# Attention's query, key and value products from float32 to split float32r, with row normalisation shared between VectorE and ScalarE

## The diff under test

In the attention's first stage the float32 products become three float32r products each: high weights with high rows, the rest of the weights with high rows, high weights with the rest of the rows. ScalarE writes the high parts of the weights (once) and of the transposed rows (the copy out of PSUM that was there), VectorE subtracts to get the rests. From the second chunk on ScalarE, and no longer VectorE, normalises the rows, as scale and bias of an activation; statistics of later rows are taken one tile at a time between VectorE's other work. The query and key weights have a load semaphore of their own. The pieces for the first maxima are read back without waiting for the stores of values, and the last row placement is issued by ScalarE's queue.

In the memory stage ScalarE normalises every other tile, X arrives in five loads (the first quarter halved), and two idle products follow the last transposes. In the experts' stage the split of the down weights ends one step earlier.

```diff
-        SPLIT_REST = {FOUND - 1: range(0, 1), FOUND: range(1, 3), FOUND + 1: range(3, 5), FOUND + 2: range(5, 8),
-                      FOUND + 3: range(8, 10), FOUND + 4: range(10, 12)}
+        SPLIT_REST = {FOUND - 1: range(0, 1), FOUND: range(1, 3), FOUND + 1: range(3, 6), FOUND + 2: range(6, 9),
+                      FOUND + 3: range(9, 12)}
...
+            def normalise(t):
+                act.wait_ge(scale_ready, t // TB + 1)
+                nc.scalar.activation(xn[t % ROUND][:, :], X[:, t, :], ACT.Identity, bias=shift[:, t:t + 1], scale=rstd[:, t:t + 1]).then_inc(n_ready[1], 1)
...
                     chunks_out(b, i)
+                    if i % 2 and b * TB + i + ROUND < NT:
+                        normalise(b * TB + i + ROUND)
...
                 for i in range(TB):
-                    normalise(b * TB + i)
+                    if i % 2 == 0:
+                        normalise(b * TB + i)
...
+            keep_running(nc, psG[1], ones, 2)
             pe.wait_ge(xT_ready, NT)
...
                 if c == 1:
                     for v in range(2):
                         sp.wait_ge(parts_stored[v], STORES)
+                    for n in range(LOADS - 1):
+                        load_one(sp, a, 0, 0, n, qk_d, v_d)
+                if c == BESIDE:
+                    for v in range(2):
                         sp.wait_ge(v_stored[v], 16 * CT)
-                    load_group(sp, a, 0, 0, qk_d, v_d)
+                    load_one(sp, a, 0, 0, LOADS - 1, qk_d, v_d)
...
+            def rows(c, some):
+                if some.start == 0:
+                    act.wait_ge(scale_ready, 1 if c == 1 else c // 2 + 1)
+                    act.wait_ge(T_done, c)
+                for j in range(some.start, some.stop):
+                    t = c * CT + j
+                    nc.scalar.activation(xn[j][:, :], X[:, t, :], ACT.Identity, bias=shift[:, t:t + 1], scale=rstd[:, t:t + 1]).then_inc(n_ready, 1)
+
+            def weights_high(i):
+                raw, high_part, _ = weights(i)
+                nc.scalar.copy(high_part, raw).then_inc(w_high, 1)
...
                 for m in range(NM):
                     high(c, m)
...
+                    if c + 1 < NCH and m in (1, 2):
+                        rows(c + 1, slice(2 * (m - 1), 2 * m))
...
+            def rows_rest(c):
+                for k in range(KD):
+                    dve.wait_ge(xT_ready, c * KD + k + 1)
+                    nc.vector.tensor_tensor(xT_rest[c % 2][:, k, :], psT[k][:, :], xT[c % 2][:, k, :], ALU.subtract).then_inc(xT_split, 1)
...
                 for j in range(CT):
+                    if c + 1 < NCH and j == CT - 1:
+                        rows_rest(c + 1)
                     dve.wait_ge(v_done, c * CT + j + 1)
...
-                        last = nc.tensor.matmul(psQ[m % 2][:, :], wqk[:, k, m * P:(m + 1) * P], xT[u][:, k, :],
-                                                start=(k == 0), stop=(k == KD - 1))
+                        nc.tensor.matmul(psQ[m % 2][:, :], wqk_high[:, k, m * P:(m + 1) * P], xT[u][:, k, :], start=(k == 0), stop=False)
+                    for k in range(KD):
+                        nc.tensor.matmul(psQ[m % 2][:, :], wqk_rest[:, k, m * P:(m + 1) * P], xT[u][:, k, :], start=False, stop=False)
+                    for k in range(KD):
+                        last = nc.tensor.matmul(psQ[m % 2][:, :], wqk_high[:, k, m * P:(m + 1) * P], xT_rest[u][:, k, :],
+                                                start=False, stop=(k == KD - 1))
...
-                        last = nc.tensor.matmul(psV[j % 2][:, 0:D], xT[u][:, k, j * P:(j + 1) * P], wv[:, k, :],
-                                                start=(k == 0), stop=(k == KD - 1))
+                        nc.tensor.matmul(psV[j % 2][:, 0:D], xT[u][:, k, tokens], wv_high[:, k, :], start=(k == 0), stop=False)
+                    for k in range(KD):
+                        nc.tensor.matmul(psV[j % 2][:, 0:D], xT[u][:, k, tokens], wv_rest[:, k, :], start=False, stop=False)
+                    for k in range(KD):
+                        last = nc.tensor.matmul(psV[j % 2][:, 0:D], xT_rest[u][:, k, tokens], wv_high[:, k, :], start=False, stop=(k == KD - 1))
```

More of the change, by code:

```diff
@@ L1030, in memory_phase @@
         ss_done = sem("ss_done"); nrm_done = sem("nrm_done"); meanw_done = sem("meanw_done")
-        n_ready = sem("n_ready"); T_done = sem("T_done"); xT_ready = sem("xT_ready"); ident_beside = sem("ident_beside")
+        n_ready = [sem(f"n_ready{u}") for u in range(2)]; scale_ready = sem("scale_ready"); T_done = sem("T_done"); xT_ready = sem("xT_ready"); ident_beside = sem("ident_beside")
         xc_ready = sem("xc_ready"); sig_ready = sem("sig_ready"); ea_ready = sem("ea_ready")
@@ L1109, in _ @@
             norms(0)
+            for t in range(1, ROUND, 2):
+                normalise(t)
             for b in range(B):
@@ L1721, in qkv_phase, with in_work @@
         xn = [sb(f"xn{j}", [P, D]) for j in range(CT)]
-        xT = [sb(f"xT{u}", [P, KD, CW]) for u in range(2)]
-        mv = sb("mv", [P, NT, 2]); rstd = sb("rstd", [P, NT]); eps = sb("eps", [P, 1])
+        xT = [sb(f"xT{u}", [P, KD, CW], F32R) for u in range(2)]
+        mv = sb("mv", [P, NT, 2]); rstd = sb("rstd", [P, NT]); eps = sb("eps", [P, 1]); shift = sb("shift", [P, NT])
         NM = 2 * KD
+        spare = [0]
+        def in_work(name, shape):
+            at = spare[0]
+            spare[0] += shape[1] * shape[2]
+            return nc.alloc_sbuf_tensor_at(f"{tag}_{name}", shape, F32R, offset=work_at + 4 * at)
+        xT_rest = [in_work(f"xT_rest{u}", [P, KD, CW]) for u in range(2)]
+        wqk_high = in_work("wqk_high", [P, KD, NM * P]); wv_high = in_work("wv_high", [P, KD, D])
         parts = [[sb(f"parts{u}{m}", [P, 3, CW], BF16) for m in range(NM)] for u in range(2)]
@@ L1746, in qkv_phase, with weights @@
         PER = -(-len(early) // ((NCH - BESIDE) * MAX_AT))
+        def weights(i):
+            if i < KD:
+                return wqk[:, i, :], wqk_high[:, i, :], wqk_rest[:, i, :]
+            return [w[:, :, :].rearrange("p k c -> p (k c)") for w in (wv, wv_high, wv_rest)]
         def early_maxima(c, i):
@@ L1824, in _ @@
             rows_out(0)
+            act.wait_ge(*wqk_loaded)
+            for i in range(KD):
+                weights_high(i)
             deviations(1, slice(CT, 2 * CT))
@@ L1831, in _ @@
                     high(c, m)
+                    if m == 0 and 0 < c <= LATER:
+                        deviations(1 + c, later(c - 1))
                     if m:
                         middle(c, m - 1)
+                    if c == 0 and m == 1:
+                        weights_high(KD)
+                    if c + 1 < NCH and m in (1, 2):
+                        rows(c + 1, slice(2 * (m - 1), 2 * m))
                 middle(c, NM - 1)
-                if c < LATER:
-                    deviations(2 + c, later(c))
                 if c == NCH - 1:
@@ L1853, in reciprocals, with scales, statistics, first_rows @@
                 dve.drain()
-            def statistics_of(some):
-                for t in range(some.start, some.stop):
-                    nc.vector.bn_stats(stats[:, t, :], X[:, t, :])
[L1858 to L1864, removed]
-                                            ALU.subtract, ALU.mult).then_inc(n_ready, 1)
+            def scales(i, some):
+                reciprocals(i, some)
+                nc.vector.scalar_tensor_tensor(shift[:, some], mv[:, some, 0], -1.0, rstd[:, some], ALU.mult, ALU.mult).then_inc(scale_ready, 1)
+            def statistics(c, i):
+                if c < LATER:
+                    t = later(c).start + i
+                    nc.vector.bn_stats(stats[:, t, :], X[:, t, :])
+            def first_rows():
+                for t in range(CT):
+                    nc.vector.tensor_scalar(xn[t][:, :], X[:, t, :], mv[:, t, 0:1], rstd[:, t:t + 1],
+                                            ALU.subtract, ALU.mult).then_inc(n_ready, 1)
+            def rows_rest(c):
+                for k in range(KD):
+                    dve.wait_ge(xT_ready, c * KD + k + 1)
+                    nc.vector.tensor_tensor(xT_rest[c % 2][:, k, :], psT[k][:, :], xT[c % 2][:, k, :], ALU.subtract).then_inc(xT_split, 1)
+            def weights_rest(i):
+                raw, high_part, left = weights(i)
+                dve.wait_ge(w_high, i + 1)
+                nc.vector.tensor_tensor(left, raw, high_part, ALU.subtract).then_inc(w_rest, 1)
             def maxima(c, i):
@@ L1873, in _ @@
             reciprocals(0, slice(0, CT))
-            rows(0)
+            first_rows()
             spreads(slice(CT, 2 * CT))
@@ L1878, in _ @@
                     nc.vector.memset(vt[u][j][:, :, HD:VC], 1.0)
+            rows_rest(0)
+            for i in range(KD):
+                weights_rest(i)
+            scales(1, slice(CT, 2 * CT))
             dve.wait_ge(*weights_loaded)
-            reciprocals(1, slice(CT, 2 * CT))
             for c in range(NCH):
```

(50 more changed lines are left out.)

30 lines of the change are left out of this document (17 added, 13 removed).

## The program it belongs to

```python
x = x + memory(_layernorm(x))
x = x + experts(_layernorm(x))
x = x + attention(_layernorm(x), Wqkv, bqkv, Wo, bo)
x = x + experts(_layernorm(x))

def attention(x, Wqkv, bqkv, Wo, bo):            # x: 4096 rows of 256 (4 x 1024); used as 8 x 512
    B, N, D_MODEL, H = (4, 512, 256, 16)         # N follows x
    qkv = x @ Wqkv.T + bqkv
    q, k, v = split(heads(qkv))
    attn = softmax(q @ k.T / sqrt(16))
    return merge(attn @ v) @ Wo.T + bo
```

## Where the time went without the edit

| what | value |
| --- | --- |
| time, median of 3 runs (lowest, highest) | 1984.2 us (1974.34, 1987.49) |
| the profiled execution's own time; its span | 1984.86 us; 1983.1 us |
| TensorE busy over the span; VectorE; ScalarE | 1879.7 us (95%); 1362.8 us (69%); 1140.0 us (57%) |
| 0 to 20 us (memory, head): TensorE, VectorE, ScalarE busy | 6.84, 13.14, 5.74 us |
| 20 to 45 us (memory, rows): TensorE, VectorE, ScalarE busy | 19.45, 21.21, 12.73 us |
| 660 to 680 us (attention, first chunk): TensorE, VectorE, ScalarE busy | 15.48, 11.31, 7.71 us |
| 700 to 720 us (attention, third chunk): TensorE, VectorE, ScalarE busy | 16.82, 14.96, 8.59 us |
| 760 to 780 us (attention, with maxima): TensorE, VectorE, ScalarE busy | 18.59, 15.88, 5.86 us |
| first weight products of the scores' own stage | shortly after 803 us |

### Profiler output for the unedited kernel

The page is one execution under the profiler, slowest core; times in us unless marked ns, Lnnn a source line. Parts: engine busy times, 40 slices in busy tenths (PEclk is TensorE's granted clock), DMA queues, the critical chain, the costliest instruction groups (busy, mean ns, idle before and its releaser), DMA issues. The chain is left out here.

```text
span 1983.1 us, 51467 instructions
## 1 busy us (share of the span) xinstructions
PE 1879.7 (95%) x19710; PEld 1431.4 (72%) x19710; DVE 1362.8 (69%) x2749; ACT 1140.0 (57%) x2304; POOL 404.0 (20%) x490
## 2 busy tenths in 40 slices
PE   6999899999999789899999999999998999999997
PEld 4677688999999443465555555555546888999996
DVE  7555678544446677899999999999934677444446
ACT  3211254444443333798889989998994534444442
POOL 1122100455551232100000000000000001555540
PEclk9999999999999999999999999999999799999999
DMA  7000021122225465421221111111005211222227
GB/s 298 1 0 0 30 80 28 59 78 78 78 78 200 123 165 142 104 49 41 54 51 48 46 41 41 40 46 35 3 3 203 85 42 28 77 77 77 77 81 273
DMA packets 85626, 151.74 MB, mean 77 GB/s; under 512 B 35860, under 2 KB 67988, under 8 KB 79060
## 3 DMA queue, kind: packets, MB, share of 16 engines
q1 hardware_dynamic: 71764, 110.09, 18.6%
q0 software_dynamic: 13632, 38.41, 6.3%
HBM read 99.30 MB, written 48.76 MB: 75 GB/s over the span
## 5 line engine op out<-in xcount | busy, mean ns | idle before, releaser
L2063 ACT ACTIVATE att_scores_pt<-att_scores_psE 128x512 f32<-128x512 f32 x1024 | 597.9, 597 | 67.8 <-PE att_scores_psE L1641 25.9
L1656 DVE TENSOR_REDUCE att_mx<-att_scores_psS 128x1 f32<-128x1024 f32 x472 | 577.8, 1224 | 48.8 <-PE att_scores_psS L1641 17.6
L1641 PE MATMUL att_scores_psE<-att_qs,att_ks 99*32 99x512 bf16 x4096 | 436.3, 381 | 4.9 <-DVE att_scores_psO L2093 4.1
L2165 PE MATMUL att_scores_psO<-att_scores_pt,att_va 128*17 128x256 f32 x4096 | 329.9, 379 | 2.9 <-ACT att_scores_osb L2068 1.3
L1641 PE MATMUL att_scores_psS<-att_ks,att_qs 96*32 96x512 bf16 x3776 | 307.6, 380 | 0.1
L1641 PEld LDWEIGHTS att_scores_psE<-att_qs,att_ks 99*32 99x32 bf16 x4096 | 135.7, 94 | 104.8 <-ACT att_scores_pt L2063 8.6
L2165 PEld LDWEIGHTS att_scores_psO<-att_scores_pt,att_va 128*17 128x17 f32 x4096 | 131.3, 98 | 103.0 <-issue 12.7
L819 PE MATMUL moe_ps<-W_rest,moe_srcT_high 128*128 (+2 forms) x824 | 201.1, 325 | 0.0
L280 POOL DMA_INDIRECT work<-normalised_rows,moe_slots_i x142 | 138.3, 974 | 269.2 <-DVE moe_slots_i L604 225.9
L623 DVE TENSOR_TENSOR moe_hidT_rest<-moe_ps,moe_hidT_high 128x384 fp32r<-128x384 f32 x142 | 79.1, 557 | 160.2 <-ACT moe_hidT_high L353 160.2
L289 POOL DMA_INDIRECT expert_rows<-work,moe_slots_i x142 | 140.2, 987 | 215.8 <-ACT work L375 189.8
(11 more groups left out here) (301 smaller groups left out, 3101.4 us busy)
## 6 DMA issues: line engine op xcount, KB each, us to landing
work<-expert_rows SPq DMA_DIRECT2D x16, 1024.0 KB, 4.9
W_gate_up<-in_gate_up_dram SPq DMA_DIRECT2D x2, 6346.0 KB, 21.9
query_key_parts<-att_qkv_parts SPq DMA_DIRECT2D x64, 192.0 KB, 2.9
normalised_rows<-work SPq DMA_DIRECT2D x64, 128.0 KB, 1.8
work<-normalised_rows SPq DMA_DIRECT2D x56, 128.0 KB, 2.3
att_qs<-query_key_parts SPq DMA_DIRECT2D x16, 384.0 KB, 4.4
att_ks<-query_key_parts SPq DMA_DIRECT2D x16, 384.0 KB, 4.6
W_down<-in_down_a_dram SPq DMA_DIRECT2D x2, 2304.0 KB, 28.5
```

What stands on the lines that cost most here:

```text
L1641: last = nc.tensor.matmul(out[j:j + 32, :], stationary[:, j:j + 32], moving, start=True, stop=True, tile_position=(0, j), skip_group_check ...
L1656: return nc.vector.tensor_reduce(a.mx[g % 2][:, v:v + 1], bank[:, :, :].rearrange("p h k -> p (h k)"), AX.X, ALU.max)
L2063: nc.scalar.activation(pt[s % 2][:, r, :], psE[use % E_BANKS][:, :], ACT.Exp, scale=HD ** -0.5).then_inc(p_ready, 1)
L2165: last = nc.tensor.matmul(psO[32 * r:32 * r + VC, cols], va[g][:, kt, r * VC:(r + 1) * VC], pt[s % 2][:, r, cols], start=(kt == 0 and part ...
```

## Timing with the edit

The kernel now needs 1.1% less time.

The kernel after took 1961.56 us (median of 6 runs, 1959.45 to 1966.14), the kernel before 1981.9 us (6 runs, 1974.34 to 1987.49). The ratio is 0.9894, with a 95% interval of 0.9872 to 0.9917: 21 us less, 16 to 25 us.

What follows compares the result with a forecast made beforehand. TensorE was taken to bound the query, key and value stage, with VectorE close behind from the fourth chunk; savings of 6 + 2.6 + 5 + 4 = 17.6 us gave 1967 us, range 1953 to 1981 us.

Steps and rivals of the forecast that it cites:

- the memory: Memory stage's head: ScalarE's rows should give 3 us and the halved first load 1 us, 4 us in all.
- the two outcomes: Whole kernel: faster by over 1% with chance 0.41, within 1% with chance 0.54.
- the products: Query, key and value stage: float32r saves 2.0 us of TensorE a chunk; 6 us in first three, 5 in last five.
- strongest other side: Attention: ScalarE's rows delay copies freeing TensorE's banks, VectorE's chain binds maxima chunks; gains shrink to 8 us, about 2000 us.
- this limit: Last five chunks: VectorE's eight reductions of 1.22 us and the single maxima buffer bind soon; saving counted half, 1 us each.
- splitting the weights is paid for: Start of the query, key and value stage: splitting the weights is paid for by their earlier release.
- the wait for the evictions: Query, key and value stage: wait of 2.6 us for the values' eviction behind a block of statistics goes.
- The rest "about nothing": Remaining parts of the change, the earlier end of the experts' down-weight split among them: worth about nothing.

## Afterwards

### Why the prediction was right, and for which wrong reason

**The total.** The prediction added 11 us for cheaper products, 2.6 us for a wait and 4 us for the memory to 17.6 us less, 1967 us; measured were 1961.6 us, 20 us below the kernel before. That the total came out is luck: its largest term brought nothing that can be measured, and what it had counted too low or at nothing made up for it. The interval of the ratio (0.9872 to 0.9917) also spans the bound of 1% between the two outcomes that it gave 0.41 and 0.54.

**The main cause.** The largest part of the gain, 11 of the 20 us, comes from when VectorE takes its statistics. Before, it took the eight statistics of later tiles in one block between the query/key remainders and the values' evictions, and TensorE, with two banks for values, stood still behind them in each of the first three chunks. With that block spread into single statistics, rows normalised by ScalarE and all products still in float32 (the new order), the kernel took 1968.7 us (0.9920 of the time before); with the same but the block put back, 1979.8 us (0.9979). The stage of queries, keys and values shows the same in the two profiles, 137.7 us without the block and 149.3 us with it; in the four profiles with the attention of before it took 146.0 to 152.1 us.

**What stays open.** The other 9 us are not taken apart as well. The kernel with the block put back was still 4 us faster than the kernel before, although its stage was not shorter. The second experts' head took 39.5 us in the kernel before and 30.7 to 31.8 us in six of the seven profiles with a part of the new attention, so up to some 8 us of the total may be the clock of that stage, which no run separates from the rest. With the statistics spread but the rows left to VectorE the kernel took 1972.2 us, also 11 us less, but its stage was only 2.9 us shorter in its profile (143.1 against 146.0 us) and its second head 8.7 us (30.7 against 39.5 us): what the spreading is worth without ScalarE's rows is not shown.

**The step that failed: the products.** The prediction priced the float32r products at 2.0 us of TensorE a chunk and counted it in full in the first three chunks (6 us) and by half in the last five (5 us). The price holds, and is rather low: the steps measured 0.23 and 0.12 us, against 0.25 and 0.13 us predicted, which makes 2.7 us a chunk. The place does not. On top of the new order the float32r products brought nothing that can be measured: 1968.7 us with float32, 1965.6 us with float32r, ratios of 0.9920 (0.9894 to 0.9947) and 0.9923 (0.9906 to 0.9940) to the kernel before. These intervals leave room for some 6 us either way, but the stage itself took 137.7 and 137.9 us in the two profiles. In the old order, with the block, the float32r products brought some 6 us (0.9971). Three readings of the traces show where the saving went.

In the early chunks the new order with float32 and the one with float32r products have about the same periods, 11.8 and 12.2 to 12.3 us by the stores. (In the second of these the stores' queue also issues the first loads for the maxima, nearly without a gap; by the starts of TensorE's transposes the periods are 11.7 and 11.9 us with float32, 11.8 and 11.4 us with float32r.) With float32, TensorE bound there: it was busy 12.14 of 12.20 us in the second chunk, as the window of that kernel says (columns: us, busy us of PE, PEld, DVE, ACT and POOL, clock, DMA share, GB/s).

```profile
681.66:693.86 12.20, 12.14 (x42) 6.87 (x41) 8.25 (x27) 8.21 (x17) 6.39 (x5) 1.00 0.80 210
```

With float32r, a chain through ScalarE takes over. From the kernel after, one turn of it, from the first high part of a chunk to that of the next (start us, us, engine, line, operation, count, idle before):

```profile
678.75 0.69 ACT L1849 ACTIVATE att_qkv_parts<-att_qkv_ps,Bqk 128x512 bf16<-128x512 f32 x1 [2.65 <-PE att_qkv_ps L2021]
...
686.33 1.07 ACT L1845 CAST att_qkv_xT<-att_qkv_ps 128x512 fp32r<-128x512 f32 x2
...
688.16 1.27 DVE L1929 TENSOR_TENSOR att_qkv_xT_rest<-att_qkv_ps,att_qkv_xT 128x512 fp32r<-128x512 f32 x2
...
688.93 1.06 PE L2021 MATMUL att_qkv_ps<-att_qkv_xT_rest,att_qkv_wqk_high 128*128 128x512 f32 x2
...
690.09 0.69 ACT L1849 ACTIVATE att_qkv_parts<-att_qkv_ps,Bqk 128x512 bf16<-128x512 f32 x1 [2.69 <-PE att_qkv_ps L2021]
```

From 678.75 to 687.40 us ScalarE makes high and middle parts and two pairs of rows and copies the next chunk's rows, with gaps of 0.3 us at most; VectorE then takes the rests of these rows, TensorE's first product of the next chunk waits for them in its last third, and ScalarE idles 2.69 us until that product is done. This turn takes 11.3 us, and TensorE's cheaper products only leave it more time to wait. It is a delay by ScalarE, which the prediction had named as its strongest other side, though by way of the next chunk's rows and not of TensorE's banks; it took away the saving of the products and no more. That this chain binds is read from the trace; no run took a piece out of it.

In the last chunks the products brought 0.5 us a chunk, not 1 us, and only together with the new order (18.8 to 18.3 us; the products alone and the new order alone stayed at some 18.8 us). TensorE was busy 1.7 us less there (15.7 against 17.4 us), but its waits for VectorE's reductions, which free the single maxima buffer, rose from 1.4 to 2.3 us a chunk: this limit the prediction had seen. And at the start the products cost 3.0 us, where the prediction wrote that splitting the weights is paid for: from the load of the weights to the first store of pieces it takes 13.5 us with the split (656.4 to 669.9 us) and 10.5 us with float32 products in the same order (659.4 to 669.9 us). TensorE waits 1.77 us for the weights' high part, and its first products run at 1.2 GHz: the granted clock was 0.61 and 0.54 in the two windows of 6 us from 657 to 669 us of the kernel after. Four chunks at 0.5 us less 3.0 us leave about nothing.

**The step that was mis-sized: the wait for the evictions.** The prediction saw the wait of 2.6 us and its cause, the block of statistics, and counted it once for the stage. It stood in each of the first three chunks; the trace of the kernel before has it twice more:

```profile
691.84 1.99 PE L1951 MATMUL att_qkv_ps<-Wv,att_qkv_xT 128*128 128x256 f32 x8 [2.60 <-DVE att_qkv_vt L1902]
...
706.13 1.99 PE L1951 MATMUL att_qkv_ps<-Wv,att_qkv_xT 128*128 128x256 f32 x8 [2.60 <-DVE att_qkv_vt L1902]
```

In some executions the clock fell behind it: the first chunk took 14.2 us in the profile of the kernel before, where the granted clock stayed at 1.00, and 15.9 us in three other profiles with the same attention code, where it fell to 0.57 to 0.69 in a stretch of 4 us behind the wait. Three waits of 2.6 us and up to three falls of about 1.6 us make 8 to 12 us. At the full clock the new order took 5.9 us out of the three chunks together (43.5 to 37.5 us); against the profile with the block put back it was 9.3 us (46.8 us).

**The memory.** Predicted were 4 us, 3 for rows shared with ScalarE and 1 for the halved first load; the memory part alone took 1981.3 us, a ratio of 0.9985 (0.9961 to 1.0009). TensorE's idle time for rows did not fall but rose from 4.7 to 6.1 us. ScalarE's rows last 610 ns where VectorE's last 403 ns, but the trace puts the waits down to VectorE's rows, so why sharing did not help is not shown. Only the halved first load (1.2 us) is seen.

**The rest "about nothing".** The split of the experts' down weights, ended one step earlier, measured 0.9985 (0.9963 to 1.0006) alone. In the traces it takes 2.7 and 2.2 us out of the two experts' stages, from the first gather to the first scatter: these took 16.1 to 16.2 us in the three kernels with the earlier end and 18.3 to 19.3 us in the eight without. That is a term of some 5 us that the prediction left out, though its own median can't tell it from nothing.

**The sum of the parts.** Attention, memory and split alone give 0.0077 + 0.0015 + 0.0015 = 0.0107 of the time, against 0.0106 for all; each of these has an interval of about 0.002 either way, so that the agreement proves little. By the traces, what stood in the place of the products' 11 us is two more waits of the kind counted once (5 us, and the clock behind them) and the split (some 5 us).

### What to carry to other kernels

A block of work on an engine that is far from busy can still hold the busiest one: look in the chain of an engine's order for what stands ahead of an eviction, and count such a wait in every turn of the loop before pricing faster products. A saving on the engine that binds ends at the next chain, here the 8.7 us from ScalarE's first high part to its copies of the next rows and the subtraction and product behind them, 11.3 us a chunk; sum that chain at the same place first. And where the clock moves several microseconds between stages from run to run, undo the parts one by one and compare medians; a pair of traces would have put 7 us on the memory and 8 us on the products.

### What the runs showed of the hardware

The clock did not fall at the same places in each execution of the same code. In eleven profiles the first experts' head, the same instructions in ten of them, took 30.7 us (four times), 31.8 to 34.3 us (three) or 38.1 to 39.5 us (four); in the first group TensorE kept 2.4 GHz, in the second it fell to 1.2 GHz for 3 to 10 us, and in the third it fell right behind the same two waits of 0.9 us and stayed there for 20 to 24 us. With these waits filled by idle products both heads stayed near 31 us in the one profile taken. The Trainium skill, "TensorE: Matmul & The Clock Gate", Part 1, says of the start of a kernel that the number of matmuls which it runs at the low clock differs from run to run. The traces show such a difference in the middle of a kernel too, with the head's 30.7 to 39.5 us.

The second experts' head took 39.5 us in the kernel before, in the kernels with the memory part or the split alone and in the one without the memory's idle products, and 30.7 to 31.8 us in the other seven, the one with filled waits among them. That is too few profiles, with one for each kernel, to say that the order in the attention decides it, and this stays open; the kernel with the block of statistics and ScalarE's rows had the short head too (30.7 us) and was only 4 us faster, so the 11 us between it and the new order with float32 products (31.8 us) do not hang on it.

ScalarE's normalising activation of 128 x 256 lasts 595 to 612 ns here where VectorE's subtraction and product lasts 400 to 410 ns; two in a row take 1.09 us.
